# Copying the up sums on ScalarE and multiplying by silu on GpSimd, in an attention and expert layer

### What is the reference?

```python
def reference(x, ...):                      # x: (1, 2048, 256) bf16
    xn = _layernorm(x, axis=-1)
    return x + attn(xn, ...) + ffn(xn, ...)

def attn(x, Wq, bq, Wk, bk, Wv, bv, Wo):    # 16 heads, 4 key heads, D = 16
    q, k, v = x @ Wq + bq, x @ Wk + bk, x @ Wv + bv
    q, k = q * cos + rotate_half(q) * sin, k * cos + rotate_half(k) * sin
    attn = einsum('bikgd,bjkd->bkgij', q, k) * D ** -0.5
    p = softmax(where(causal, attn, min))
    return einsum('bkgij,bjkd->bikgd', p, v).reshape(b, t, H * D) @ Wo

def ffn(x, ...):                            # 8 experts, 2 per token, I = 176; shared IS = 704
    probs = softmax(x @ gate_w.T)
    top_w, top_i = top_k(probs, 2);  top_w = top_w / sum(top_w)
    g, u = x @ w_gate[e], x @ w_up[e]       # float32
    expert_out = (silu(g) * u) @ w_down[e]
    moe_out = sum over the two experts of expert_out * combine
    shared_out = (silu(x @ sw_gate) * (x @ sw_up)) @ sw_down
    return moe_out + shared_out * sigmoid(x @ shared_gate_w)
```

### What was edited?

VectorE's multiplication of the up sums by (tanh+1)*gate is divided in two: ScalarE copies the up half out of `ps_gu` to a new buffer `u_sb`, and GpSimd multiplies that copy. The bank of `ps_gu` is free after VectorE's `silu` step. The sigmoid gate of the shared experts is computed for each block of 512 tokens (`tanh_b`, `gates`) and no longer within the routing. One half of the keys' buffer is cleared by VectorE at the start, the other by GpSimd after the last rotation (`zero`), with the clearing of the scatter buffer in memory after it (`fill`); the subtraction that makes an expert's low weights is in four parts; ScalarE's queue starts its weight loads after the inputs have arrived; expert weights are loaded after the last rotated block is stored. `plan()` gets these steps, new costs and new biases, so the order of steps changes on all engines.

```diff
+E_PARTS = 4
...
     if kind == "gate":
-        return ("hidden", *step[1:])
+        return ("silu", *step[1:])
...
-BIAS = {"ffn": 8000.0, "ffn_late": -400.0, "lead": 0.85, "score": 3000.0, "score_first": 400.0, "early": 0.0}
+BIAS = {"later": 700, "shared": 0, "ffn": 4000, "ffn_late": 0, "lead": 0.9, "score": 1500, "score_first": 200, "early": 0}
...
+LATER = ("low_e", "scatter", "take_e", "zero")
+SHARES_PORT = ("stats", "norm", "rope")
...
         if kind == "scatter":
-            return [("route", 4), ("low_e", E - 1)]
+            return [("route", 4), ("fill",)]
...
         if kind == "raw_e":
-            return of("low_e", n - 1) + [("split_low", PIECES_GU + PIECES_DN - 1)]
+            return of("low_e", E_PARTS * n - 1) + [("split_low", PIECES_GU + PIECES_DN - 1), ("save", NB - 1, KINDS - 1)]
...
         if kind == "tanh":
-            return of("up", n) + of("silu", n - 2)
+            return of("copy_u", n) + of("silu", n - 2)
+        if kind == "copy_u":
+            return of("up", n) + of("hidden", n - 2)
...
-            return [("rest", c, tiles_of(c) - 1), ("route", 2)] + ([("save_y", c - 2)] if c - 2 >= SHARED else [])
+            return [("rest", c, tiles_of(c) - 1), *([("gates", c // 2), ("rope", NB - 1, KINDS - 1)] if c < SHARED else [])] + ([("save_y", c - 2)] if c - 2 >= SHARED else [])
...
+            if kind in SHARES_PORT:
+                ready = max(ready, clock["pool"])
...
+            if kind in LATER:
+                order += BIAS["later"]
...
-            nc.gpsimd.memset(k_z[:, 0, :, :].rearrange("p h t -> p (h t)").bitcast(F32), 0.0).then_inc(s_zero, 1)
             nc.gpsimd.memset(q_st[:, :, :].rearrange("p h t -> p (h t)").bitcast(F32), 0.0).then_inc(s_zero, 1)
             nc.gpsimd.memset(cmat[:, :, :, :].rearrange("p n t c -> p (n t c)").bitcast(F32), 0.0).then_inc(s_zero, 1)
-            nc.gpsimd.memset(k_z[:, 1, :, :].rearrange("p h t -> p (h t)").bitcast(F32), 0.0).then_inc(s_zero, 1)
...
+                if step[0] == "zero":
+                    after(pool, s_rope, ("rope", NB - 1, KINDS - 1))
+                    nc.gpsimd.memset(k_z[:, 1, :, :].rearrange("p h t -> p (h t)").bitcast(F32), 0.0)\
+                        .then_inc(s_zero, 1)
...
+                if step[0] == "hidden":
+                    n = nth[step]
+                    after(pool, a_ok, ("silu", *step[1:]))
+                    after(pool, u_ok, ("copy_u", *step[1:]))
+                    if n >= 2:
+                        pool.wait_ge(lo_ok, n - 1)
+                    nc.gpsimd.tensor_tensor(h_sb[:, n % 2, :], u_sb[:, n % 2, :], act_g[:, n % 2, :],
+                                            ALU.mult).then_inc(h_ok, 1)
...
         @block.scalar
         def _(act):
 
+            act.wait_ge(s_x[NB - 1], 16)
...
+                if step[0] == "copy_u":
+                    n = nth[step]
+                    after(act, gu_full, ("up", *step[1:]))
+                    if n >= 2:
+                        act.wait_ge(h_ok, n - 1)
+                    nc.scalar.copy(u_sb[:, n % 2, :], s_gu(gu_no[("gate", *step[1:])])[:, SUB:2 * SUB]).then_inc(u_ok, 1)
...
                     if c < SHARED:
+                        after(act, s_gates, ("gates", c // 2))
                         if c == 0:
-                            after(act, s_route, ("route", 2))
                             after(act, s_rope, ("rope", NB - 1, KINDS - 1))
...
+            nc.vector.memset(k_z[:, 0, :, :].rearrange("p h t -> p (h t)").bitcast(F32), 0.0).then_inc(s_kz, 1)
...
-                if step[0] == "hidden":
-                    n = nth[step]
-                    after(dve, a_ok, ("silu", *step[1:]))
-                    if n >= 2:
-                        dve.wait_ge(lo_ok, n - 1)
-                    nc.vector.tensor_tensor(h_sb[:, n % 2, :], s_gu(gu_no[("gate", *step[1:])])[:, SUB:2 * SUB],
-                                            act_g[:, n % 2, :], ALU.mult).then_inc(h_ok, 1)
```

More of the change, by code:

```diff
@@ L58 @@
 N_BLOCKS = len(BLOCKS)
-LAST_BLOCKS = [qb for g, qb in BLOCKS if g == KV_HEADS - 1]
+FIRST_OF = [min(b for b, (h, _) in enumerate(BLOCKS) if h == g) for g in range(KV_HEADS)]
+LAST_OF = [max(b for b, (h, _) in enumerate(BLOCKS) if h == g) for g in range(KV_HEADS)]
+COMPLETE = sorted((max(b for b, (_, q) in enumerate(BLOCKS) if q == qb), qb) for qb in range(NB))
+LAST_BLOCKS = [qb for _, qb in COMPLETE]
 FETCHES = [(TPB * qb + t, s) for qb in LAST_BLOCKS for t in range(TPB) for s in range(TOP)]
@@ L133, in length @@
     return ns
[L136 to L143, removed]
+COST = {"negate": 1000, "causal": 645, "turn_max": 230, "join": 530, "out": 500, "turn_out": 440, "divide": 640,
+        "gate": 4 * 118, "up": 4 * 118, "tanh": 300, "silu": 330, "copy_u": 300, "hidden": 730, "high": 300, "low": 730,
+        "down": 3 * 118, "rest": 3 * 118, "chunk_out": 560, "stats": 2400, "root": 250, "norm": 1800, "xpose": 620,
+        "store_xt": 690, "rope": 1150, "evac": 590, "xround": 1000, "vstore": 560, "logit": 400, "route": 2700,
+        "tanh_b": 200, "gates": 100, "softmax": 300, "rank": 250, "split": 800, "split_low": 1800, "take_e": 1150,
+        "low_e": 2800 / E_PARTS + 60, "raw_e": 500, "raw_s": 1000, "save_e": 500, "zero": 3600, "fill": 1000, "ones": 1800,
+        "load_group": 480 * 2 * GROUP, "scatter": 980, "load_e": 1500, "load_x": 500, "turn_x": 225, "take_x": 500,
+        "save_y": 500, "fetch": 1000, "mix": 400, "load_xe": 500, "lift": 480, "lifted": 900, "project": 450,
+        "at": 480, "resid": 400, "final": 650, "store": 500}
+LATER = ("low_e", "scatter", "take_e", "zero")
+SHARES_PORT = ("stats", "norm", "rope")
 def plan():
@@ L166, in plan @@
         "vstore": ("dve", [("vstore", b) for b in tokens]), "logit": ("dve", [("logit", b) for b in tokens]),
+        "tanh_b": ("act", [("tanh_b", b) for b in tokens]), "gates": ("dve", [("gates", b) for b in tokens]),
         "rope": ("dve", [("rope", b, n) for b in tokens for n in range(KINDS)]),
@@ L175, in plan @@
         "raw_e": ("sp", [("raw_e", e) for e in range(E)]), "take_e": ("act", [("take_e", e) for e in range(E)]),
-        "low_e": ("pool", [("low_e", e) for e in range(E)]), "save_e": ("sp", [("save_e", e) for e in range(E)]),
-        "ones": ("sp", [("ones",)]),
+        "low_e": ("pool", [("low_e", e, n) for e in range(E) for n in range(E_PARTS)]), "save_e": ("sp", [("save_e", e) for e in range(E)]),
+        "zero": ("pool", [("zero",)]), "fill": ("sp", [("fill",)]), "ones": ("sp", [("ones",)]),
         "load_group": ("sp", [("load_group", g) for g in range(1, KV_HEADS)]),
@@ L187, in plan @@
         "rest": ("pe", [("rest", *s) for s in tiles]), "tanh": ("act", [("tanh", *s) for s in tiles]),
-        "silu": ("dve", [("silu", *s) for s in tiles]), "hidden": ("dve", [("hidden", *s) for s in tiles]),
+        "silu": ("dve", [("silu", *s) for s in tiles]), "copy_u": ("act", [("copy_u", *s) for s in tiles]),
+        "hidden": ("pool", [("hidden", *s) for s in tiles]),
         "high": ("act", [("high", *s) for s in tiles]), "low": ("pool", [("low", *s) for s in tiles]),
@@ L209, in plan @@
     nth = {s: n for _, queue in streams.values() for n, s in enumerate(queue)}
-    clock = {"pe": 0.0, "dve": 0.0, "act": 0.0, "pool": 6000.0, "sp": 0.0}
+    clock = {"pe": 0.0, "dve": 0.0, "act": 0.0, "pool": 5500.0, "sp": 0.0}
     done = {}
@@ L244, in needs @@
             return [("proj", step[1], 2 * KINDS + 1)]
+        if kind == "tanh_b":
+            return [("logit", step[1]), ("root", 1)]
+        if kind == "gates":
+            return [("tanh_b", step[1])]
         if kind == "rope":
@@ L268, in needs @@
         if kind == "low_e":
-            return of("take_e", n)
+            return [("take_e", step[1])]
         if kind == "save_e":
-            return of("low_e", n)
+            return [("low_e", n, E_PARTS - 1)]
+        if kind == "zero":
+            return [("rope", NB - 1, KINDS - 1)]
+        if kind == "fill":
+            return [("zero",)]
         if kind == "ones":
-            return [("raw_e", E - 1)]
+            return [("fill",)]
         if kind == "load_group":
             g = step[1]
-            return [("ones",), *streams["save"][1]] if g == 1 else [("out", 4 * (g - 1) - 1)]
+            return [("ones",), *streams["save"][1]] if g == 1 else [("out", LAST_OF[g - HALF])]
         if kind == "turn_max":
@@ L373, in plan @@
                 ready = 7000.0
-            if kind == "split":
-                ready = 9000.0 + 500 * n
+            if kind == "split" and n < LANDINGS:
+                ready = 12000.0 + 1000 * n
             if kind in M_KINDS:
@@ L390, in plan @@
             order = start + ns - length(step)
+            if kind in ffn_kinds and step[1] < SHARED:
+                order -= BIAS["shared"]
             if kind in ffn_kinds:
@@ L660, in _ @@
                     .then_inc(s_ones[0], 16)
[L662 to L667, removed]
             for step in steps:
@@ L699, in _ @@
```

(55 more changed lines are left out.)

33 lines of the change are left out of this document (18 added, 15 removed).

### What did one profiled run look like?

How to read it: one execution, slowest core, us unless ns; L and a number is a source line. 1 busy time by engine, 2 the same in 40 slices (tenths; PEclk the granted TensorE clock), 3 DMA queues, 4 the chain that set the end, 5 groups by cost and what they waited for, 6 DMA issues and landing times.

```text
span 696.9 us, 11769 instructions
## 1 busy us (share of the span) xinstructions
PE 598.0 (86%) x3858; PEld 346.6 (50%) x3924; DVE 525.9 (75%) x1151; ACT 453.3 (65%) x966; POOL 223.9 (32%) x253
## 2 busy tenths in 40 slices
PE   0287759988999999999999999999999998988782
PEld 0273443441466666666665656655566553333331
DVE  6758878999678887888768787778777778997011
ACT  1365641640177868677787786777878677978881
POOL 8441333477321211311212123211212125762221
PEclk9999975995699999999999999999999999999885
DMA  9334765551100000010055543655533532322001
GB/s 320 155 98 118 252 213 170 161 196 51 53 1 3 1 0 2 8 32 8 14 178 188 175 149 120 169 175 182 186 106 110 169 103 71 105 68 62 22 24 60
DMA packets 33387, 74.53 MB, mean 107 GB/s; under 512 B 4896, under 2 KB 25120, under 8 KB 28976
## 3 DMA queue, kind: packets, MB, share of 16 engines
q1 hardware_dynamic: 29920, 65.79, 28.9%
q0 software_dynamic: 2560, 6.30, 3.0%
q10 hardware_dynamic: 848, 1.70, 0.7%
HBM read 48.74 MB, written 24.51 MB: 105 GB/s over the span
## 4 chain that ended last, share of the span: by engine, by line
PE 61%; DVE 20%; ACT 7%; issue 6%; DMA 2%; POOL 2%; SPq 1%; POOLq 0%; ACTq 0%; DVEq 0%
PE ps_m L1269 16%; PE ps_e L1289 15%; PE ps_gu L1337 11%; DVE mx L1097 10%; PE ps_d L1355 9%; PE ps_o L1303 4%; ACT prob L874 4%; PE ps_m L1272 2%; DMA x_t<-scr_y,place 1%; PE ps_m L1312 1%; DVE work L1141 1%; DVE x_in L985 1%; DVE y_all L1025 1%; DVE work L1149 1%; DVE mean_b L968 1%
## 5 line engine op out<-in xcount | busy, mean ns | idle before, releaser
L1097 DVE TENSOR_REDUCE mx<-ps_m 128x1 f32<-128x512 f32 (+3 forms) x640 | 364.8, 606 | 45.4 <-PE ps_m L1272 19.9
L874 ACT ACTIVATE prob<-ps_e 128x512 bf16<-128x512 f32 (+3 forms) x640 | 315.5, 536 | 94.6 <-PE ps_o L1303 63.0
L1269 PE MATMUL ps_m<-k_z,q_st 128*128 128x512 bf16 (+3 forms) x603 | 215.4, 372 | 24.5 <-DVE mx L1097 18.3
L1289 PE MATMUL ps_e<-qte,k_z 128*128 128x512 bf16 (+3 forms) x614 | 205.2, 357 | 14.9 <-ACT prob L874 11.1
L807 POOL TENSOR_TENSOR h_lo<-work,h_hi 128x256 fp32r<-128x256 f32 x94 | 68.3, 731 | 269.4 <-ACT h_hi L899 269.1
L1269 PEld LDWEIGHTS ps_m<-k_z,q_st 128*128 128x128 bf16 x640 | 61.1, 97 | 126.5 <-DVE mx L1097 107.6
L1289 PEld LDWEIGHTS ps_e<-qte,k_z 128*128 128x128 bf16 x640 | 60.7, 97 | 90.8 <-ACT prob L874 68.2
L1141 DVE SCALAR_TENSOR_TENSOR work<-work,ps_gu 128x256 f32<-128x256 f32 x94 | 39.1, 416 | 49.4 <-ACT work L892 48.9
L1337 PE MATMUL ps_gu<-x_r,ws_gu 128*128 128x256 f32 x384 | 71.2, 318 | 1.7 <-DVE work L1149 1.5
L801 POOL TENSOR_SCALAR_AFFINE_SELECT prob<-prob 128x512 bf16<-128x512 bf16 x64 | 41.1, 643 | 97.5 <-ACT prob L874 97.2
L892 ACT ACTIVATE work<-ps_gu 128x256 f32<-128x256 f32 x94 | 36.0, 384 | 48.9 <-PE ps_gu L1337 45.9
(11 more groups left out here) (132 smaller groups left out, 545.4 us busy)
## 6 DMA issues: line engine op xcount, KB each, us to landing
we<-scr_w SPq DMA_DIRECT2D x23, 1216.0 KB, 5.9
scr_w<-we SPq DMA_DIRECT2D x8, 1216.0 KB, 7.3
scr_y<-land SPq DMA_DIRECT2D x23, 256.0 KB, 6.1
land<-in_wex SPq DMA_DIRECT2D x8, 608.0 KB, 4.7
scr_s<-k_z SPq DMA_DIRECT2D x2, 1472.0 KB, 9.8
land<-scr_s SPq DMA_DIRECT2D x23, 128.0 KB, 2.1
x_in<-in_x SPq DMA_DIRECT2D x8, 256.0 KB, 3.9
out<-y_all SPq DMA_DIRECT2D x8, 256.0 KB, 2.1
```

The lines of the kernel that those rows point to most:

```text
L874: nc.scalar.activation(prob[:, n % P_RING, off:], ps_e[:, n % E_BANKS, off:], ACT.Exp, scale=SCALE).then_inc(e_exp, 1)
L1097: nc.vector.tensor_reduce(mx[:, i % TPB, h, kb:kb + 1], ps_m[:, slot % M_BANKS, 0:width(i, kb)], AX.X, ALU.max).then_inc(m_free, 1)
L1269: mm = pe.matmul(bank, q_st[:, g % HALF, i * P:(i + 1) * P], k_z[:, g % HALF, h, kb * BLK:kb * BLK + w], start=True, stop=kb < qb)
L1289: mm = pe.matmul(ps_e[:, n % E_BANKS, off:], k_z[:, BLOCKS[b][0] % HALF, h, j * P:(j + 1) * P], qte[:, b % QTE_RING, off:], start=True, st ...
```

### How fast was the old version?

| | before |
|---|---|
| time, median of 3 runs | 696.95 us |
| time of the profiled execution | 698.64 us |
| its span in the trace | 696.9 us |
| mean granted TensorE clock | 0.938 |
| TensorE busy | 598.0 us (86%) |
| VectorE busy | 525.9 us (75%) |
| ScalarE busy | 453.3 us (65%) |
| GpSimd busy | 223.9 us (32%) |

### What was predicted before the run?

The prediction took TensorE to bound the middle, with the gain before 174 us. Start 6, VectorE 6.5, filler 5 and middle 3 made about 20 us, less 1 to 2 at the end: 678 us, range 660 to 692.

### Faster or slower?

Change in run time: -4.1%.

The changed kernel takes 667.60 us (median of 4 runs, 666.89 to 668.17) against 696.85 us before: a ratio of 0.9586, 95% interval 0.9562 to 0.9611, or 29.25 us less. The profiled execution took 666.89 us, its span 664.0 us, at a mean granted TensorE clock of 0.955.

What follows compares the result with a forecast made beforehand.

Steps and rivals of the forecast that it cites:

- TensorE bounds the middle, so little is left there: From 174 to 540 us TensorE is busy 353.95 of 366 us, so little is left whatever the elementwise engines do.
- The win lies before 174 us: Before 174 us TensorE works only 118.1 us at a low clock; from 105 us VectorE's row maxima hold the scores back.
- 6.5 us for VectorE's early products and 3 us from the middle: Up-sum product leaves VectorE: 16 of 94 before 174 us, 6.5 us; 3 us more where TensorE waits for maxima mid-kernel.
- 6 us for a faster start: At the start, keys' memsets leave GpSimd's start and weight loads are held back: first transposes about 6 us sooner.
- 5 us from earlier filler, since the shared experts no longer wait for the routing: Shared experts' first sums leave before the routing, so TensorE gets filler earlier at a better clock: perhaps 5 us.
- Less 1 to 2 us in the last stretches: In the last stretches ScalarE's exponentials are waited for, a loss of 1 to 2 us.
- The strongest way to be slower: New order and ScalarE's 36 us more delay exponentials; GpSimd's products and VectorE's maxima stretch each other: 705 us; slower 0.07.

### Why the time and the direction were right, and the reasons only in part

**Main cause.** The kernel became 29 us faster (667.60 against 696.85 us) mainly because its steps were put in another order, not because of the product that moved. The kernel before, with nothing but the plan's biases changed, took 679.5 instead of 697.4 us, which is 17.9 of the 29 us. The changed kernel with the product given back to VectorE, and planned for that, took 668.0 us: the move from VectorE to ScalarE and GpSimd was worth nothing that could be measured (ratios to the kernel before 0.9580 and 0.9586, each sure to about 3 us). The 11 us that are left are not taken apart.

**How the order saves time.** VectorE needs 362 to 365 us for the row maxima and ScalarE 315 us for the exponentials, and both live on what TensorE makes. In the old order the two took turns at the ends: between 105 and 174 us VectorE was busy 62.8 us and ScalarE 20.6 us; from 645 to 680 us ScalarE was busy 29.1 and VectorE 3.6 of 35 us. In the new order more exponentials run beside the early maxima: 81 of 640 were done by 174 us instead of 40, and 56 instead of 110 were left after 610 us. With only the biases changed, 88 were done by 174 us and 84 were left after 610 us. The count left near the end ranks all eight kernels as their times do: 131 left at 712.5 us, 115 at 701.4, 110 at 697, 92 at 689.5, 84 at 679.5, 81 at 678.8, 60 at 668.0 and 56 at 667.6. The early count does not (88 at 679.5 us against 81 at 667.6), since a list can buy early exponentials with feed-forward work that is then missing.

**What held the exponentials in the old order.** GpSimd issued 32 scatters in one run from 134.8 to 175.1 us, the causal masking of finished exponentials stood behind them, TensorE's product with the values behind that, and ScalarE, waiting for that product to free its buffers, had no exponential for 32.3 us. In the changed kernel the scatters are mixed with the maskings, and the longest such wait ahead of 190 us was 1.5 us. With the biases alone the run of scatters was still there, and the wait was 11.1 us. That the freed scatters make up much of the remaining 11 us is likely but not shown: they were not tried alone.

**The clock.** TensorE's granted clock between 105 and 174 us was 0.75 before: 1.00 from 125 to 155 us, but 0.55 from 105 to 125 us and 0.53 from 155 to 185 us, near its 1.2 GHz level. In those last 30 us it made little but scores and masks for the maxima; the trace has 64 matmuls there, against 196 in the changed kernel at 1.00. Between 105 and 174 us a 128x512 score matmul took 501 ns before and 388 ns with the biases alone, where the clock was 1.00; in the changed kernel the clock was 0.95. The profiled span is 32.9 us shorter: TensorE's busy time fell by 22.2 us with the same matmuls to do, its idle time by 10.7. With the biases alone it was 13.0 and 4.9 of 17.9 us. So the larger part of the gain stands as shorter busy time and not as shorter waits. The order changes both, and no run holds one of them fixed.

**"TensorE bounds the middle, so little is left there": right.** It was busy 354 of the 366 us from 174 to 540 us before and after, and 359 us with the product on VectorE. The stretch still gained a little: the clock rose from 0.98 to 1.00, and 47 more matmuls were done in it.

**"The win lies before 174 us": right for the larger part.** By 174 us the lead in exponentials was 41; it was 57 at 540 us and 53 at 610 us. But the reason given, that the row maxima hold the scores back, was at most part of it: between 105 and 174 us TensorE waited only 5.0 us for maxima. The low clock cost it more, about 8 us by an estimate from 73 score matmuls of 501 instead of 388 ns, and ScalarE lost its time behind the scatters.

**"6.5 us for VectorE's early products and 3 us from the middle": wrong, with the weight in the wrong place.** The sum took busy time of VectorE in a stretch where it was 91% busy as time of the kernel. VectorE was full there because the list gave it maxima and, with the exponentials held back, little else was ready; only 4 of the 94 products, 1.5 us, lay between 105 and 174 us at all. With the product on VectorE and a list of its own the kernel took 668.0 us, so this term is 0 within about 3 us, not 9.5. The move was also smaller than its operations add up to: it took 25.2 us of busy time off VectorE, not 38, and ScalarE's rose by 18.3 us, not 36. The fall of TensorE's waits for maxima, from 18.3 to 2.6 us, came with the order: with the biases alone they fell to 6.3 us, with the product on VectorE in a planned list they were 3.5 us, and with the product moved but the old biases 13.7 us.

**"6 us for a faster start": the mechanism held, its worth isn't shown.** The first transposes came 8.2 us sooner. But the new start tried in the old list made the kernel 4 us slower (701.4 us). The second transposes still waited for VectorE's copy, which that list puts behind the scaling of all blocks, and came 0.6 us sooner instead of 8; and the clearing of the scatter buffer, moved behind the expert weights in that run, held GpSimd's scatters by 9.5 us. In the changed list the second transposes came at 20.9 us instead of 30.9, and what that is worth isn't shown.

**"5 us from earlier filler, since the shared experts no longer wait for the routing": wrong for this kernel.** By 105 us the traces have 97 gate and up matmuls before and 96 after, and fewer for the down products, 39 against 60. The feed-forward part wasn't ahead; the attention was. The earlier filler is possible: in the changed kernel with the old biases it was 120 and 84. The new biases give that room to the attention.

**"Less 1 to 2 us in the last stretches": wrong side.** TensorE's waits for exponentials after 540 us did grow, from 8.3 to 8.9 us. But half as many exponentials were left after 610 us, and the end is where the time came off.

**What was missing.** The plan's biases stood in the diff and had no term in the sum. They are 17.9 us on the kernel before and 10 to 11 us when taken out of the changed kernel. The rest, 679.5 down to 668.0 us, comes with the start, the gates by block, the scatters that no longer wait for the expert weights, the split subtraction and the plan's costs together; with the old biases this rest and the moved product were worth 19.5 us (698.35 to 678.83 us). The two halves overlap, and each alone gives about two thirds of the gain. The parts of the rest were not tried one by one in a list laid for them, so what each is worth stays open. The gain was forecast at 19 us and was 29; that the terms added up to two thirds of it is not to their credit.

**The strongest way to be slower was real, in the old order.** The forecast named ScalarE's copies and GpSimd's slower product as what could delay the exponentials, for 705 us. With the product moved and the old list kept the kernel took 712.5 us: ScalarE stood 19.6 us for GpSimd's product and TensorE 15.4 us for exponentials instead of 11.1. In the changed kernel the list leaves room for it, and ScalarE stands 11.6 us for the product.

### What carries over to other kernels?

In a kernel whose engines run fixed lists, price the order first: look for stretches where two engines that should work side by side take turns, count the tiles of each kind done by then and left near the end, and ask which line of the diff moves those counts. Where an engine stands idle, follow its wait back through the lists: here ScalarE's led over the product with the values and the masking to a run of scatters on GpSimd, an engine that was busy only a third of the time. Work taken from an engine that isn't the limit over the whole span can be worth nothing, even if a stretch shows it 91% busy. And when one part is tried alone, lay the list anew for it: the same product cost 15 us in one unfitting list, 22 us the other way in another, and nothing in a fitting one.

### What did the runs show of the hardware?

A tiny operation on VectorE can take as long as GpSimd's work beside it. Before, VectorE's cast of 128x4 elements took 5.10 us while GpSimd cleared buffers, and ended at 12.18 us, where the clearing of the values' tile ended at 12.16; in the changed kernel, with GpSimd's clearing over sooner, it took 0.17 us. Four scalings of 128x256 still took 3.99 us beside GpSimd's subtraction, and 0.87 us without it; in the changed kernel's timelines of VectorE and GpSimd:
```profile
6.92 0.17 DVE L1022 CAST mean_b<-mv 128x4 bf16<-128x4 f32 x1
...
16.12 3.99 DVE L1039 TENSOR_SCALAR x_in<-x_in,rstd 128x256 bf16<-128x256 bf16 x4
...
25.75 0.87 DVE L1039 TENSOR_SCALAR x_in<-x_in,rstd 128x256 bf16<-128x256 bf16 x4
...
16.38 3.65 POOL L809 TENSOR_TENSOR ws_gu<-work,ws_gu 128x768 fp32r<-128x768 f32 x2 [10.68 <-ACT ws_gu L898]
```
The slow scalings end at 20.11 us and the subtractions at 20.03. The page "SBUF — State Buffer" of the Trainium skill, section "Who interferes with whom", says that VectorE in some of its modes and GpSimd share a pair of ports, which the first to issue holds for its whole instruction. The trace agrees: the scalings end just behind the subtractions, which took no longer for it (3.65 us for two, where the next two took 1.80 and 1.85).

What reads `ps_m` or `ps_gu` was not slowed: with 67 us more of GpSimd's work, a row maximum took 605 ns against 606, and VectorE's (tanh+1)*gate took 414 ns against 416.
